# Scores of the first attention from raw x and centred weights, in a four-layer hybrid block on one core

## The chip, the cores and the metric

The kernel runs on one core of a Trainium2 chip. The metric is the time of one execution on the device in microseconds (us), lower is better. The engines are TensorE (PE; its weight loads are PEld), VectorE (DVE), ScalarE (ACT), GpSimd (POOL) and SyncE (SP), each with its own instruction queue that is worked off in order; they meet at semaphores.

## What is computed

Input x is 8 sequences of 512 tokens of 128 features, float32. Four layers follow, each x = x + f(layernorm(x)): an additive attention (a), a top-2 mixture of experts, a windowed attention with rotary positions (b), and the mixture of experts again. Only the first is touched:

```python
x = x + _L0_attn_a_ref(_layernorm(x, axis=-1), Wl, Wr, att_l, att_r, Wf, ln_gamma, ln_beta)

fl = (h @ Wl.T).reshape(b, n, H, HD).transpose(0, 2, 1, 3)
fr = (h @ Wr.T).reshape(b, n, H, HD).transpose(0, 2, 1, 3)
sl = jnp.einsum('bhnd,d->bhn', _leaky(fl), att_l[0])
sr = jnp.einsum('bhnd,d->bhn', _leaky(fr), att_r[0])
score = (sl[:, :, :, None] + sr[:, :, None, :]) / TEMPER
p = jax.nn.softmax(score, axis=-1)
ctx = jnp.einsum('bhnm,bhmd->bhnd', p, fr)
y = h + ctx.transpose(0, 2, 1, 3).reshape(b, n, d) @ Wf.T
return layernorm(y) * ln_gamma + ln_beta
```

`sl` does not depend on the softmax's axis and falls out, so the kernel needs only `sr`: 8 heads by 8 sequences, 64 rows of 512 scores, and one context per sequence and head.

## The kernel before

x lies in SBUF as 32 tiles of 128 tokens (128 partitions, the tokens) by 128 features; a group is one sequence, 4 tiles. Every engine's program is written out by hand, with semaphores; loops over groups have two groups per turn, with buffers used in turn.

Loading: SP issues the first two quarters of x (`X_CUTS`, semaphores `x_in[0]` and `x_in[1]`), ScalarE the first pack of constants (`const_in`: identity, the head mask, the attention vector, WrT) and then the second half of x (`x_in[2]`). SP waits for that and issues the second and third pack.

First attention, score stage. VectorE takes the statistics of each tile (`tile_stats`, L849), then `make_rstd` (L870 to L896) gets mean and reciprocal deviation of one half of the tiles at a time: three sums, three more, a shift, a subtraction and three Newton rounds, small operations of 128 by 16 each of which waits for the one before; `between(k)` puts other work between its steps. For the first half that is the second half's statistics, for the second half the first normalised groups. Three constants stand between (L949 to L951: the centring matrix identity minus 1/128, a bf16 copy, and the attention vector spread over the heads); TensorE starts when the last is done. `norm` (L914) writes xn = (x - mean) * rstd into a buffer of two groups, 4 instructions a group, and behind group g + 2 the leaky maximum of group g.

Per group then: ScalarE copies xn to `h`, which the context and the residual need (L668); TensorE transposes xn (4 instructions, L1305); ScalarE copies the transpose to SBUF (`xnT`, L671); TensorE multiplies by WrT (L1342, 128 by 512, two instructions); ScalarE writes 0.01 times the product (L680) and VectorE the maximum of both (L957), the leaky function; TensorE multiplies that by the attention vector, placed by GpSimd in the columns of that sequence (`attb`, L554), and adds it to the 64 score rows in bank 4 (L1338). TensorE's order in a turn is: transposes of group g, scores of g - 3, projection of g - 1.

After the last score: VectorE takes the maximum (L962), ScalarE the exponential with its sum (L685), VectorE the reciprocal (L964) and the scaling of the 64 by 512 weights (L966); TensorE transposes them (L1347) and multiplies them with `h` (L1358). GpSimd adds beta to x meanwhile (L561, eight additions of 128 by 512), released by the last score. The context, the output projection, the layernorm of y and the other three layers follow.

## Time and profile before

| | us |
|---|---|
| median of 3 runs | 849.73 |
| lowest, highest | 848.01, 852.43 |
| the profiled execution | 850.68 |
| its span, first to last instruction | 848.9 |
| TensorE, VectorE, ScalarE, GpSimd busy | 639.6, 452.5, 469.5, 496.8 |
| mean granted clock of TensorE, as a share of 2.4 GHz | 0.848 |

```profile
span 848.9 us, 17768 instructions
...
PE   2842775978787606958999999999967597888850
...
DVE  6559571211111167967999999999757121111114
...
PEclk9955556999998956978999999999985699999985
```

One digit is a fortieth of the span (21.2 us): the engine's busy share in tenths, and the clock that was granted to TensorE, in tenths of full speed. The score stage of the first attention fills the first two digits.

### The profile page before, as it was taken

How to read it: one execution, taken by the hardware profiler on the slowest of the kernel's cores; microseconds unless marked ns; L12 is line 12 of the kernel's file. 1: busy time of each engine (PE TensorE's matmuls, PEld its weight loads, DVE VectorE, ACT ScalarE, POOL GpSimd, SP SyncE). 2: the span in 40 equal slices, each digit the busy share in tenths (PEclk: the TensorE clock that was granted, in tenths of full speed). 3: DMA queues.
4: the chain of work that ended last, by engine and by line, in shares of the span. 5: the costliest groups of instructions: out<-in, count | busy, mean ns of one | idle time of the engine just before them, and what ended most of it. 6: DMA issues, size and time to landing. Idle time of an engine off the chain costs nothing.

```text
span 848.9 us, 17768 instructions
## 1 busy us (share of the span) xinstructions
PE 639.6 (75%) x5348; PEld 451.7 (53%) x5348; DVE 452.5 (53%) x1360; ACT 469.5 (55%) x1131; POOL 496.8 (59%) x524
## 2 busy tenths in 40 slices
PE   2842775978787606958999999999967597888850
PEld 1232643755565403536777777777664375555540
DVE  6559571211111167967999999999757121111114
ACT  1406452755454304849988898989756153333320
POOL 0050007777777501978888897888700677777750
PEclk9955556999998956978999999999985699999985
DMA  5000041222222260363333322232002123222219
GB/s 203 0 1 1 1 150 47 78 78 75 78 78 75 66 223 0 120 211 114 98 94 83 86 86 80 81 86 56 1 1 100 45 62 95 75 78 78 75 45 295
DMA packets 50641, 69.95 MB, mean 82 GB/s; under 512 B 7856, under 2 KB 37808, under 8 KB 50480
## 3 DMA queue, kind: packets, MB, share of 16 engines
q1 hardware_dynamic: 41744, 51.37, 19.1%
q0 software_dynamic: 8192, 16.92, 6.8%
q10 hardware_dynamic: 672, 1.25, 0.5%
q8 instruction: 16, 0.26, 0.1%
q14 instruction: 17, 0.14, 0.1%
HBM read 48.47 MB, written 21.04 MB: 82 GB/s over the span
## 4 chain that ended last, share of the span: by engine, by line
POOL 36%; issue 21%; PE 18%; DMA 9%; DVE 9%; SPq 3%; ACT 2%; POOLq 1%; ACTq 1%; DVEq 0%
POOL sb_results L645 14%; POOL sb_results L581 11%; POOL y_dram L590 9%; PE bank L1408 4%; PE ps_s L1430 3%; DMA sb_w2b<-in_w 2%; PE ps_s L1322 2%; DMA y_dram<-sb_results,sb_yrow_i 2%; DMA sb_results<-y_dram 2%; SPq L500 1%; DMA qk_dram<-sb_results 1%; POOL sb_vd L629 1%; PE ps_s L1315 1%; DVE sb_stat L849 1%; POOL sb_vp L628 1%
## 5 line engine op out<-in xcount | busy, mean ns | idle before, releaser
L581 POOL DMA_INDIRECT sb_results<-xn_dram,sb_token_i x128 | 122.5, 957 | 158.5 <-DVE sb_token_i L1134 120.1
L645 POOL TENSOR_TENSOR sb_results<-sb_results,sb_pack_third 128x512 f32<-128x512 f32 x128 | 162.8, 1280 | 33.2 <-ACT sb_results L815 32.8
L821 ACT ACTIVATE sb_results<-ps_s,sb_nm 128x128 f32<-128x128 f32 x512 | 147.6, 385 | 14.3 <-DVE sb_nm L1242 11.2
L590 POOL DMA_INDIRECT y_dram<-sb_results,sb_yrow_i x128 | 125.1, 977 | 45.4 <-issue 37.5
L751 ACT ACTIVATE sb_results<-ps_s 128x512 f32<-128x512 f32 x96 | 57.3, 597 | 167.5 <-PE ps_s L1430 167.5
L1430 PE MATMUL ps_s<-sb_xs,sb_w1b 128*128 128x512 f32 x192 | 109.1, 713 | 40.9 <-DMA sb_w2b<-in_w 38.6
L1438 PE MATMUL bank<-sb_w2b,sb_results 128*128 128x128 f32 x1024 | 120.1, 275 | 0.0
L1438 PEld LDWEIGHTS bank<-sb_w2b,sb_results 128*128 128x128 f32 x1024 | 117.2, 192 | 1.4 <-issue 1.0
L1238 DVE COPY_PREDICATED ps_s<-sb_causal,ps_s 128x256 f32<-128x256 int32 x256 | 97.1, 423 | 17.8 <-PE ps_s L1480 16.5
L1150 DVE TENSOR_TENSOR sb_both<-sb_results,sb_chosen 128x8 f32<-128x8 f32 x32 | 5.5, 171 | 178.5 <-PE ps_s L1417 178.5
L1242 DVE TENSOR_REDUCE sb_nm<-ps_s 128x2 f32<-128x256 f32 x256 | 95.9, 417 | 0.0
L1480 PE MATMUL ps_s<-sb_kb,sb_hw 73*128 73x256 bf16 x512 | 81.3, 280 | 12.7 <-ACT sb_results L821 9.4
L1430 PEld LDWEIGHTS ps_s<-sb_xs,sb_w1b 128*128 128x128 f32 x192 | 40.8, 228 | 85.3 <-issue 67.3
L815 ACT ACTIVATE sb_results<-bank 128x512 f32<-128x512 f32 x128 | 80.2, 626 | 5.7 <-PE bank L1490 5.2
L1490 PE MATMUL bank<-sb_pack_first,sb_results 128*128 128x128 f32 x512 | 78.3, 275 | 0.4 <-ACT sb_results L821 0.4
L1164 DVE TENSOR_TENSOR sb_results<-bank,sb_sw 128x512 f32<-128x512 f32 x32 | 22.1, 692 | 89.6 <-issue 63.7
L1480 PEld LDWEIGHTS ps_s<-sb_kb,sb_hw 73*128 73x128 bf16 x512 | 43.4, 99 | 35.8 <-ACT sb_results L821 22.7
L1490 PEld LDWEIGHTS bank<-sb_pack_first,sb_results 128*128 128x128 f32 x512 | 60.8, 143 | 2.9 <-issue 0.9
L1508 PE MATMUL bank<-sb_results,sb_vp 128*32 128x128 f32 x1024 | 54.5, 285 | 1.2 <-POOL sb_results L645 0.2
L1508 PE MATMUL bank<-sb_results,sb_vd 128*32 128x128 f32 x1024 | 51.6, 273 | 0.0
L617 POOL TENSOR_TENSOR sb_results<-sb_results 128x512 f32<-128x512 f32 x16 | 20.4, 1299 | 46.7 <-ACT sb_results L788 46.7
L751 ACT ACT_TABLE_LOAD x32 | 41.1, 1283 | 0.6
(169 smaller groups left out, 976.2 us busy)
## 6 DMA issues: line engine op xcount, KB each, us to landing
sb_hw<-qk_dram SPq DMA_DIRECT2D x32, 288.0 KB
sb_kb<-qk_dram SPq DMA_DIRECT2D x288, 32.0 KB
sb_results<-y_dram SPq DMA_DIRECT2D x12, 512.0 KB, 8.4
qk_dram<-sb_results SPq DMA_DIRECT2D x8, 768.0 KB, 5.5
xn_dram<-sb_hw SPq DMA_DIRECT2D x8, 520.0 KB, 4.0
sb_w1b<-in_w SPq DMA_DIRECT2D x16, 256.0 KB, 2.7
sb_w2b<-in_w SPq DMA_DIRECT2D x16, 256.0 KB, 3.4
sb_results<-xn_dram,sb_token_i POOLq DMA_INDIRECT x128, 2.5
```

The costliest lines, as they stand in the source:

```text
L581: pool.indirect_dma_start(xg[:, k, j, :], None, xn_dram[n], bass.IndirectOffsetOnAxis(ap=token_i[:, s:s + 1], axis=0))\
L590: pool.indirect_dma_start(y_dram[n], bass.IndirectOffsetOnAxis(ap=yrow_i[:, s:s + 1], axis=0), ys[:, k, j, :], None).then_inc(y_out[r][k], 16)
L645: pool.tensor_tensor(pTc[:, s % LANES].rearrange("p (k q) -> p k q", q=P), pT[:, s % LANES].rearrange("p (k q) -> p k q", q=P), C["causal_ ...
L751: act.activation(hid[:, c], bank[1 + c], ACT.Gelu).then_inc(gelu_done[r], 1)
L821: ins = act.activation(pb[:, s0 % LANES, k, :], ps_s[s0 % 2][:, 2 * k * P:(2 * k + 1) * P], ACT.Exp, bias=nm[:, s0 % 2, k:k + 1])
L1238: dve.copy_predicated(pair[:, :, 0, :], causal[:].unsqueeze(1).broadcast_to([P, 2, P]), pair[:, :, 1, :])\
L1242: dve.tensor_reduce(nm[:, par, 2 * half:2 * half + 2], sc[:, 2 * half:2 * half + 2, 0, :], AX_X, ALU.max, negate=True).then_inc(nm_ready, 1)
L1430: pe.matmul(bank[1 + c], w1b[:, u, c * P:(c + 1) * P], xs[:, k % 2], start=True, stop=True)\
L1438: ins = pe.matmul(bank[5 + k % 2][:, j * D:(j + 1) * D], hid[:, c, j * P:(j + 1) * P], w2b[:, u, c, :], start=(c == 0), stop=(c == FC - 1))
L1480: ins = pe.matmul(ps_s[s % 2][:, 2 * k * P:(2 * k + 2) * P], qb[0:KR1, q, k, j * P:(j + 1) * P], kb[0:KR1, q, k, j * P:(j + 2) * P], start ...
L1490: ins = pe.transpose(bank[4 + s % 2][:, k * P:(k + 1) * P], pb[:, s % LANES, k, :], ident[:])
L1508: ins = pe.matmul(bank[6 + q % 2][k * VC:(k + 1) * VC, j * P:(j + 1) * P], v[:, q % 2, j, k, :], share[:, s % LANES, k * P:(k + 1) * P], s ...
```

## The change

Normalising x before the projection is replaced by two facts: centring x's features can be done by the weights (centre times WrT), and a positive factor per token passes through the leaky function and the score product, so that it can be applied to the score rows. TensorE centres WrT by one product, ScalarE copies it (`wrc`), and the transposes take raw x as soon as it is loaded. The reciprocal deviation is written out by VectorE once per token tile, sequence and head (`rep_of`), turned by four products into the layout of the score rows (bank 5), copied to SBUF (`scale_of`, which lies in the buffer of xn) and multiplied with the scores into `scored`; maximum and exponential read that. `h` is written from x directly: groups 0 and 1 by ScalarE, 2 to 7 by VectorE, between the maxima. The three constants go ahead of the statistics. The leaky maxima 0 and 1 stand between the steps of the first half's deviation, 2 and 3 between those of the second half's, 4 to 7 behind h of groups 2, 3, 5 and 7. The loops over groups are written out.

```diff
--- before.py
+++ after.py
@@ -180,6 +180,8 @@
         negms = sb("negms", [P, TILES])
         xn = sb("xn", [P, 2, GT, D])
         xnT = sb("xnT", [P, 2, GT * P])
+        scored, scale_of = (xn[:, k].rearrange("p j d -> p (j d)") for k in range(2))
+        rep_of = scale_of[:, 0:GT * GROUPS * HA].rearrange("p (j r) -> p j r", j=GT)
         hw = sb("hw", [P, TILES, D + TOPK])
@@ -204,6 +206,7 @@
         raw_lg = bank[2][:, 0:TILES * E].rearrange("p (t e) -> p t e", e=E)
         centre = sb("centre", [P, P])
         rwc = sb("rwc", [P, E])
+        wrc = sb("wrc", [P, D])
         top = sb("top", [P, TOPK, TILES])
         pick = sb("pick", [P, TOPK, TILES, E])
         best = sb("best", [P, TILES])
@@ -288,7 +291,7 @@
         dve_chain = [sem(f"dve_chain{k}") for k in range(5)]
         stat_done = sem("stat_done")
         spacer = {e: sem("spacer_" + e) for e in ("pool", "act", "dve")}
-        xn_ready = sems("xn_ready", 4)
+        xn_ready = {2: sem("xn_ready2")}
         h_kept = {r: sem(f"h_kept{r}") for r in (0, 1, 3)}
         xn_out = {r: sem(f"xn_out{r}") for r in (1, 3)}
         xT_ready = sems("xT_ready", 4)
@@ -319,6 +322,10 @@
         lg_ready = {r: sem(f"lg_ready{r}") for r in (1, 3)}
         centre_made = sem("centre_made")
         rw_centred = sem("rw_centred")
+        wr_centred = sem("wr_centred")
+        wrc_ready = sem("wrc_ready")
+        x_normed = sem("x_normed")
+        scale_ready = sem("scale_ready")
         rw_ready = sem("rw_ready")
         took_ready = {r: sem(f"took_ready{r}") for r in (1, 3)}
         rank_ready = {r: sem(f"rank_ready{r}") for r in (1, 3)}
@@ -663,26 +670,30 @@
             def copy_xn(r, g, u):
-                if r == 0:
-                    hold(xn_ready[r], g + 1)
-                    act.activation(h[:, bass.ds(g * GT, GT), :], xn[:, u], ACT.Copy).then_inc(h_kept[r], 1)
                 act.wait_ge(xnT_read[r], g + 1)
                 act.wait_ge(xT_ready[r], g + 3)
                 act.activation(xnT[:, u], bank[u], ACT.Copy).then_inc(xnT_ready[r], 1)
-            def additive(g, u):
-                if have(g, 0):
-                    copy_xn(0, g, u)
-                if have(g, 1):
-                    hold(sr_done, g)
-                    hold(fr_ready, g + 2)
-                    act.activation(leaky[:, 1 - u], bank[2 + (1 - u)], ACT.Copy, scale=0.01).then_inc(fr_scaled, 1)
-            by_group(act, additive, 1)
+            act.wait_ge(wr_centred, 1)
+            act.activation(wrc[:], bank[5][:, 0:D], ACT.Copy).then_inc(wrc_ready, 1)
+            for g in range(GROUPS + 1):
+                if g < GROUPS:
+                    copy_xn(0, g, g % 2)
+                if g >= 1:
+                    G = g - 1
+                    hold(sr_done, G + 1)
+                    act.wait_ge(fr_ready, G + 3)
+                    act.activation(leaky[:, G % 2], bank[2 + G % 2], ACT.Copy, scale=0.01).then_inc(fr_scaled, 1)
+                if g in (5, 7):
+                    H = (5, 7).index(g)
+                    act.wait_ge(x_normed, 1)
+                    for t in range(H * GT, (H + 1) * GT):
+                        ins = act.activation(h[:, t, :], x[:, t, :], ACT.Identity, bias=negms[:, t:t + 1],
+                                             scale=rstd[:, t:t + 1])
+                    ins.then_inc(h_kept[0], 1)
             act.wait_ge(a_dve, 1)
-            act.activation(pa[0:HAB, :], bank[4][0:HAB, :], ACT.Exp, bias=nmax[0:HAB, :],
+            act.activation(pa[0:HAB, :], scored[0:HAB, :], ACT.Exp, bias=nmax[0:HAB, :],
                            accum_out=psum_row[0:HAB, :]).then_inc(a_act, 1)
             act.wait_ge(a_pe, 1)
             act.activation(paT[:, 0:GT * HAB], bank[5][:, 0:GT * HAB], ACT.Copy).then_inc(a_act, 1)
@@ -901,35 +912,12 @@
                 s = slice(half * TILES // 2, (half + 1) * TILES // 2) if half < 2 else slice(0, TILES)
                 dve.scalar_tensor_tensor(negms[:, s], mean[:, s], -1.0, rstd[:, s], ALU.mult, ALU.mult).then_inc(a_dve, 1)
-            def norm(r, post, lag, ln):
-                def body(g, u):
-                    if have(g, 0):
-                        if later(g):
-                            dve.wait_ge(xT_ready[r], g + 1)
-                            dve.wait_ge(h_kept[r], g - 1)
-                        for j in range(GT):
-                            t = g * GT + j
-                            ins = dve.tensor_scalar(xn[:, u, j, :], flat(x[:, tile(t), :]), mean[:, tile(t)],
-                                                    rstd[:, tile(t)], ALU.subtract, ALU.mult)
-                        ins.then_inc(xn_ready[r], 1)
-                    if have(g, lag):
-                        post(g - lag, (u - lag) % 2)
-                def first_groups(k):
-                    if k % 4 == 0:
-                        body(k // 4, k // 4 % 2)
-                make_rstd(ln, 1, first_groups)
-                with dve.Fori(HALF // 2, GROUPS // 2) as i:
-                    for u in range(2):
-                        body(i * 2 + u, u)
-                for g in range(GROUPS, GROUPS + lag):
-                    body(g, g % 2)
+            dve.wait_ge(consts_made, 6)
+            dve.wait_ge(const_in, 16)
+            dve.tensor_scalar(centre[:], C["ident"][:], 1.0 / D, None, ALU.subtract).then_inc(centre_made, 1)
+            dve.tensor_scalar(attpad[:, GROUPS * HA - HA:GROUPS * HA], C["head_of"][:], attr[:, 0:1], None, ALU.mult)\
+                .then_inc(consts_made, 1)
+            dve.tensor_copy(before_bf[:], C["before"][:]).then_inc(consts_made, 1)
             for c, (t0, t1) in enumerate(X_CUTS[:2]):
                 dve.wait_ge(x_in[c], 16)
                 for t in range(t0, t1):
@@ -940,26 +928,47 @@
                 if k == 0:
                     dve.wait_ge(x_in[2], 16)
                 tile_stats(x, TILES // 2 + k)
+                if k in (2, 8):
+                    leaky_part((2, 8).index(k))
+            def leaky_part(G):
+                dve.wait_ge(fr_scaled, G + 1)
+                dve.tensor_tensor(leaky[:, G % 2], leaky[:, G % 2], bank[2 + G % 2], ALU.max).then_inc(leaky_ready, 1)
             make_rstd(LN_X, 0, second_half)
+            s = slice(0, TILES // 2)
+            dve.scalar_tensor_tensor(negms[:, s], mean[:, s], -1.0, rstd[:, s], ALU.mult, ALU.mult).then_inc(x_normed, 1)
             for t in range(TILES - 2, TILES):
                 tile_stats(x, t)
-            dve.wait_ge(consts_made, 6)
-            dve.wait_ge(const_in, 16)
-            dve.tensor_scalar(centre[:], C["ident"][:], 1.0 / D, None, ALU.subtract).then_inc(centre_made, 1)
-            dve.tensor_copy(before_bf[:], C["before"][:]).then_inc(consts_made, 1)
-            dve.tensor_scalar(attpad[:, GROUPS * HA - HA:GROUPS * HA], C["head_of"][:], attr[:, 0:1], None, ALU.mult)\
-                .then_inc(consts_made, 1)
-            def leaky_part(G, u):
-                dve.wait_ge(fr_scaled, G + 1)
-                dve.tensor_tensor(leaky[:, u], leaky[:, u], bank[2 + u], ALU.max).then_inc(leaky_ready, 1)
-            norm(0, leaky_part, 2, LN_X)
+            def keep_h(g):
+                for t in range(g * GT, (g + 1) * GT):
+                    ins = dve.tensor_scalar(h[:, t, :], x[:, t, :], mean[:, t:t + 1], rstd[:, t:t + 1],
+                                            ALU.subtract, ALU.mult)
+                ins.then_inc(h_kept[0], 1)
+            def more_leaky(k):
+                if k in (1, 9):
+                    leaky_part((1, 9).index(k) + 2)
+            make_rstd(LN_X, 1, more_leaky)
+            dve.tensor_copy(rep_of[:].rearrange("p j (b h) -> p j b h", h=HA),
+                            rstd[:].rearrange("p (b j) -> p j b", j=GT).unsqueeze(3).broadcast_to([P, GT, GROUPS, HA]))                .then_inc(x_normed, 1)
+            for g in range(2, GROUPS):
+                keep_h(g)
+                if g in (2, 3, 5, 7):
+                    leaky_part((2, 3, 5, 7).index(g) + 4)
             ch = new_chain()
+            dve.wait_ge(scale_ready, 1)
+            ch.did(dve.tensor_copy(scale_of[0:HAB, :], bank[5][0:HAB, :]))
+            ch.settle()
             dve.wait_ge(sr_done, GROUPS + 2)
-            dve.tensor_reduce(nmax[0:HAB, :], bank[4][0:HAB, :], AX_X, ALU.max, negate=True).then_inc(a_dve, 1)
+            ch.did(dve.tensor_tensor(scored[0:HAB, :], bank[4][0:HAB, :], scale_of[0:HAB, :], ALU.mult))
+            ch.settle()
+            dve.tensor_reduce(nmax[0:HAB, :], scored[0:HAB, :], AX_X, ALU.max, negate=True).then_inc(a_dve, 1)
             dve.wait_ge(a_act, 1)
             ch.did(dve.reciprocal(prec[0:HAB, :], psum_row[0:HAB, :]))
             ch.settle()
@@ -1310,7 +1319,10 @@
                 u = g % 2
                 if g >= 2:
                     pe.wait_ge(xnT_ready[r], g - 1)
-                pe.wait_ge(y_added if r == 1 else x_added, g + 1)
+                if r == 0:
+                    pe.wait_ge(x_in[min(g // 2, 2)], 16)
+                else:
+                    pe.wait_ge(y_added if r == 1 else x_added, g + 1)
                 for j in range(GT):
                     ins = pe.transpose(bank[u][:, j * P:(j + 1) * P], x[:, g * GT + j, :], ident[:])
                 ins.then_inc(xT_ready[r], 1)
@@ -1328,20 +1340,31 @@
             pe.matmul(bank[4][0:HAB, :], zeros[:, 0:HAB], zeros[:, :], start=True, stop=True)
             pe.sem_inc(sr_done, 2)
-            def additive(g, u):
-                if have(g, 0):
-                    transposed(0, g, u)
-                if have(g, 3):
-                    pe.wait_ge(attb_ready, g - 2)
-                    pe.wait_ge(leaky_ready, g - 2)
-                    pe.matmul(bank[4][0:HAB, :], attb[:, 1 - u], leaky[:, 1 - u], start=False, stop=True,
+            pe.wait_ge(centre_made, 1)
+            pe.matmul(bank[5][:, 0:D], centre[:], W["WrT"][:], start=True, stop=True).then_inc(wr_centred, 1)
+            for g in range(GROUPS + 3):
+                if g < GROUPS:
+                    turn_raw(0, g)
+                if g == GROUPS - 1:
+                    pe.wait_ge(x_normed, 2)
+                    for j in range(GT):
+                        ins = pe.matmul(bank[5][0:HAB, j * P:(j + 1) * P],
+                                        rep_of[:, j], ident[:], start=True, stop=True)
+                    ins.then_inc(scale_ready, 1)
+                if g >= 3:
+                    G = g - 3
+                    pe.wait_ge(attb_ready, G + 1)
+                    pe.wait_ge(leaky_ready, G + 1)
+                    pe.matmul(bank[4][0:HAB, :], attb[:, G % 2], leaky[:, G % 2], start=False, stop=True,
                               skip_group_check=True).then_inc(sr_done, 1)
-                if have(g, 1):
-                    pe.wait_ge(xnT_ready[0], g)
-                    pe.matmul(bank[2 + (1 - u)], W["WrT"][:], xnT[:, 1 - u], start=True, stop=True).then_inc(fr_ready, 1)
-            by_group(pe, additive, 3, first=4)
+                if 1 <= g <= GROUPS:
+                    G = g - 1
+                    if G == 0:
+                        pe.wait_ge(wrc_ready, 1)
+                    pe.wait_ge(xnT_ready[0], G + 1)
+                    pe.matmul(bank[2 + G % 2], wrc[:], xnT[:, G % 2], start=True, stop=True).then_inc(fr_ready, 1)
             pe.wait_ge(a_dve, 2)
             for j in range(GT):
                 ins = pe.transpose(bank[5][:, j * HAB:(j + 1) * HAB], pa[0:HAB, j * P:(j + 1) * P], ident[0:HAB, 0:HAB])
```

## Rows read from the trace of the kernel before

**Rows 1.** Stretches: us, busy us (instructions) per engine, granted clock, DMA share, GB/s

```profile
0.00:15.00 15.00, 0.14 (x1) 0.17 (x2) 8.79 (x57) 0.16 (x1) 1.50 (x11) 1.00 0.78 262
...
44.00:46.00 2.00, 0.68 (x4) 0.50 (x4) 0.86 (x1) 0.36 (x1) 2.00 (x3) 0.74 0.00 0
```

**Rows 2.** Timeline, VectorE to 15 us: start, duration, engine, line, operation [idle before, releaser]

```profile
5.54 3.19 DVE L849 BATCH_NORM_STATS2 sb_stat<-sb_x 128x6 f32<-128x128 f32 x16 [5.54 <-DMA sb_x<-in_x]
...
9.78 0.29 DVE L849 BATCH_NORM_STATS2 sb_stat<-sb_x 128x6 f32<-128x128 f32 x1 [0.64 <-DMA sb_x<-in_x]
...
10.69 0.16 DVE L883 TENSOR_SCALAR sb_seed<-sb_vareps 128x16 int32<-128x16 int32 x1
...
14.12 0.21 DVE L949 TENSOR_SCALAR sb_centre<-sb_pack_first 128x128 f32<-128x128 f32 x1
...
14.38 0.23 DVE L951 TENSOR_SCALAR sb_attpad<-sb_pack_first 128x8 f32<-128x8 f32 x1
...
14.80 1.15 DVE L914 TENSOR_SCALAR sb_xn<-sb_x,sb_mean,sb_rstd 128x128 f32<-128x128 f32 x4
```

**Rows 3.** Timeline, TensorE and ScalarE from 14 to 19 us

```profile
14.86 1.94 PE L1328 MATMUL bank<-sb_zeros 128*64 128x512 f32 x2 [14.86 <-DVE sb_attpad L951]
...
16.07 1.28 ACT L668 ACT_TABLE_LOAD   x1 [14.68 <-DVE sb_xn L914]
...
16.73 2.33 PE L1305 MATMUL ps_s<-sb_pack_first,sb_xn 128*128 128x128 f32 x8
...
18.85 1.92 PE L1342 MATMUL ps_s<-sb_xnT,sb_pack_first 128*128 128x512 f32 x2
```

**Rows 4.** Chain that ended last, 19 to 42 us: start, duration, engine, tile, line

```profile
19.06 1.72 PE ps_s L1342 x2
...
22.84 1.12 DVE sb_xn L914 x4
24.09 0.63 PE ps_s L1305 x4
24.72 1.00 PE bank L1338 x2
25.73 1.06 PE ps_s L1342 x2
...
40.91 1.06 PE bank L1338 x2
```

**Rows 5.** Timeline behind the last score, 42 to 45 us

```profile
41.99 0.68 DVE L962 TENSOR_REDUCE sb_nmax<-bank 64x1 f32<-64x512 f32 x1 [1.23 <-PE bank L1338]
42.11 10.01 POOL L561 TENSOR_TENSOR sb_x<-sb_x,sb_pack_second 128x512 f32<-128x512 f32 x8 [3.23 <-PE bank L1338]
...
43.33 1.25 POOL L561 TENSOR_TENSOR sb_x<-sb_x,sb_pack_second 128x512 f32<-128x512 f32 x1
...
43.70 1.16 DVE L966 TENSOR_SCALAR sb_pa<-sb_pa,sb_prec 64x512 f32<-64x512 f32 x1
```

**Rows 6.** DMA issues: count, KB each, median us from issue to landing

```profile
sb_pack_third<-in_pack_third SPq DMA_DIRECT2D x1, 1472.0 KB, 6.1
...
sb_pack_first<-in_pack_first ACTq DMA_DIRECT2D x1, 196.5 KB, 4.0
```

**Rows 7.** Groups by line elsewhere (busy us, mean ns, idle before): 128-column products; h tiles

```profile
L1438 PE MATMUL bank<-sb_w2b,sb_results 128*128 128x128 f32 x1024 | 120.1, 275 | 0.0
...
L719 ACT ACTIVATE sb_hw<-sb_x,sb_negms,sb_rstd 128x128 f32<-128x128 f32 x32 | 12.7, 483 | 2.5 <-DVE sb_negms L902 2.5
```

**Rows 8.** Groups by line and shape, 14 to 43 us

```profile
L957 DVE TENSOR_TENSOR sb_leaky<-sb_leaky,ps_s 128x512 f32<-128x512 f32 x8 | 5.5, 687 | 9.0 <-ACT sb_leaky L680 9.0
...
L671 ACT ACTIVATE sb_xnT<-ps_s 128x512 f32<-128x512 f32 x8 | 4.7, 589 | 0.1
...
L668 ACT ACTIVATE sb_hw<-sb_xn 128x512 f32 x6 | 3.8, 627 | 1.2 <-DVE sb_xn L914 1.2
...
L554 POOL COPY sb_attb<-sb_attpad 128x64 f32 x8 | 2.3, 284 | 34.6 <-PE bank L1338 21.0 <-PEq L1329 13.3 <-issue 0.2
```

## The prediction, made before the change was run

> **What bounds the kernel now.** I read the stretches first [rows 1]. In the first 15 us TensorE does one instruction, while VectorE is busy for 8.79 and the DMA engines deliver x. So the first attention's score stage has a head without TensorE. The head is VectorE's [rows 2]: 16 tile statistics from 5.54, the first half's deviation from 8.76, with the second half's statistics between its steps, then three constants from 14.12, and the first normalised tile at 14.80. TensorE begins at 14.86 and gets its first transpose at 16.73 [rows 3]. Behind the head the chain is TensorE almost without a break until the last score [rows 4]: per group four transposes (0.63), a score product (1.00) and a projection (1.06), about 2.6 us. The last score ends at S = 41.97, and from there the kernel is one dependent chain: maximum, exponential, reciprocal, scaling, transposes [rows 5]. Whatever moves S moves the rest, as nothing behind it is tied to a fixed time: the largest pack is issued behind the second half of x, at 10 us, and takes 6.1 us [rows 6].
>
> **What starts earlier.** The transposes now take raw x. x arrives in quarters at 5.54 and (same length of transfer) about 7, and the second half at 9.78; the first pack is there at 0.75 + 4.0 = 4.75 [rows 2, 6]. The three constants come first on VectorE: 0.39 us from 4.75 on, before x is there, so they cost nothing and take 0.39 off the way to 14.80. TensorE needs them (0.25 us from attpad's end to its start before [rows 2, 3]) and starts at 5.45 instead of 14.86.
>
> **TensorE, first groups, at the slow level.** The durations, not the clock column, tell the level here: the zero product took 1.94, eight transposes 2.33, the first projection 1.92 in the row and 1.72 on the chain, against 1.06 later [rows 3, 4]. They ran at 1.2 GHz, and the level of 2.4 was there behind that projection, some 6 us after TensorE began. I take the same again: zero product 5.45 to 7.4; centred weights 0.5 (such a product of 128 columns takes 0.235 at the high level, 512 of them 120.1 us in pairs of instructions [rows 7], so twice that) to 7.95; transposes of groups 0 and 1 at 1.1 each, to 9.1 and 10.2; projection 0 at 1.6 to 11.8. Copying the centred weights on ScalarE (0.2 to 0.4, done by 8.3) lies under the transposes. The table load of 1.28 stood behind the wait for xn [rows 3]; even if it stands behind the new wait, the weights are there at 9.6, ahead of 10.2: nothing.
>
> **VectorE becomes the longer queue.** ScalarE scales projection 0 until 12.5, so the first leaky maximum, put behind three of the second half's statistics, makes VectorE wait from 10.76 to 12.55, a new stall of 1.8 us. Queued behind it are the rest of both deviations, six normalisations and seven maxima; TensorE waits for the maxima. Then, without further idleness: maximum 0.65; the steps from the seed on with the last statistics, 3.4 (10.69 to 14.12 before [rows 2]), with one maximum between, 0.65, and the negated means, 0.1: 17.4; the second half's first six steps 0.6, twelve more at 0.2 (2.4; a step shows 0.17 and a gap), two maxima 1.3: 21.7. The replicated deviation (256 columns) costs between 0.2 (128 columns, the centring row [rows 2]) and 0.7 (512, a maximum [rows 8]); I take 0.3, as 256 lies nearer to the first in rate: 22.0. Six groups of h at 1.05 (0.26 per tile, from four tiles in 1.12 [rows 4]) are 6.3, four maxima 2.7 [rows 8]: 31.0. Two waits come in, 0.8 in all: the maximum of group 5 and, above all, that of group 6 (28.3, where VectorE is ready at 27.6) wait for TensorE's projections (below). The last maximum ends at 31.8.
>
> **TensorE beside it.** From 11.8, with 2.4 GHz: transpose 2, projection 1, transpose 3, score 0, projection 2 end at 16.1 (0.6 + 1.1 + 0.55 + 1.0 + 1.05). Three full rounds of 2.6 to 24.0; transpose 7 to 24.6; the four new products that turn the deviation (0.24 each) to 25.5, where the deviation has been ready since 22.0, so the wait put ahead of score 4 and projection 6 costs only their own 0.9; score 4 and projection 6 to 27.6; score 5 and projection 7 to 29.6; score 6 to 30.6. Score 7 waits for the last maximum: 31.9 to 32.95. So S falls from 41.97 to 32.95: **9.0 us**. TensorE has 1.3 us to spare and VectorE is late last. The copy of the scale rows (0.69, as a maximum) starts when the last maximum is done and ends at 32.5, under score 7; were that cover gone it would cost 0.7.
>
> ScalarE loses eight copies of xn to h (0.63 each [rows 8]) and gets two groups of h at 1.56 (32 tiles took 12.7 [rows 7]). The first, from 22.05 to 23.6, stands ahead of the copy of group 6, needed at 25.5; the second, from 28.3 to 29.9, ahead of the last scaling, done at 30.5 with VectorE asking at 31.1. Both hide, with 0.6 to spare. Its wait for the means (17.4) costs nothing at 22. GpSimd's eight small copies keep their place behind the scores. Writing the loops out adds instructions but no waits; I price it at zero, between -0.2 and +0.3 (the issue gaps on the chain are 0.02 to 0.14).
>
> **The multiplication and what follows.** It adds 0.71 between S and the maximum (0.69 and a 0.02 gap, as the leaky maxima of the same width [rows 8]), and the exponential reads SBUF, +0.03 by the 0.63 and 0.60 of the two ScalarE copies [rows 8]. But the scaling of the weights by the reciprocal took 1.16 for 512 columns where four tiles of 128 took 1.12 with four fixed costs [rows 4, 5]. It began at 43.70, inside the second of GpSimd's eight additions, and ended at 44.86, 0.28 after the third was due (43.33 + 1.25 = 44.58). I read that as waiting for the end of the addition. The additions start 0.14 after S in both kernels, so that end is S + 2.61. The scaling was asked at S + 1.73 and would now be at S + 2.47: still before, so it ends at S + 2.89 as before, and the multiplication is free by 0.14 us.
>
> The Trainium skill says of this (SBUF — State Buffer, Who interferes with whom) that VectorE and GpSimd share a port pair as an exclusive lock, and that the later one waits for the other's whole instruction. The trace agrees: the 1.16 us end where the next addition would have begun, plus 0.28. By that rule the multiplication costs 0 or one addition; by a plain slowing under contention it would cost 0.74.
>
> **The sum.** The profiled execution took 850.68 us (span 848.9); 850.7 - 9.0 = 841.7. The median of the runs shown is 849.73, 0.95 lower, so a median of the changed kernel may stand near 840.7; I keep 841.7.
>
> **Rivals.**
> *The scaling misses the end of the second addition.* With only 0.14 us of margin, a slower exponential or an earlier start of GpSimd puts it behind the third, S + 3.86 + 0.28, 1.25 later than forecast: 842.9. A slowing without a lock gives 842.4. Chance 0.28.
> *VectorE's queue is longer than I have it.* Six groups of h pay for GpSimd's copies between them (0.28 each by their row [rows 8], 1.7 in all), the first maximum comes 1 us later (projection 0 behind a later rise), and the replicated copy takes 0.7: S about 3 later, gain 6: 844.7. Against it: the xn tiles took 1.12 with those same copies running. Chance 0.12.
> *The clock does not rise: slower.* The place is the loop. At the slow level a group costs 1.1 + 1.94 + 1.72 = 4.8 us; eight from 7.95, with 2.4 for the new products and stalls, end S at 48.7 instead of 41.97, so 857.4. Since each slow microsecond wastes about a half, and 1.3 are spare, the change turns to a loss once the rise comes more than 20 us after 11.5. For it: the head has pauses that the old one had not. Against: the old one rose after the same run of zero product, eight transposes and one projection, and stayed up through the pause of VectorE's making before 24.09. Chance 0.04.
> *The gain is given back later.* The clock fell at about 45.0, three us after S (0.74 over 44 to 46 [rows 1]), and must rise again for the stages behind. Shifted by 9 us, such edges may fall otherwise: by the three us that one took, each can cost or give about 1.5, since slow work takes twice the time. Four against the change at once leave 845.7 or more. Chance 0.05.
> *It does not start early*: something else holds TensorE until 14, no gain. The rows show no such wait. Chance 0.01.
>
> **How the numbers follow.** Forecast 0.50, the rivals 0.28, 0.12, 0.04, 0.05, 0.01. A measurement of this kernel tells about 0.5%, 4.25 us, from no change; so faster is everything below 845.5: 0.50 + 0.28 + 0.10 of the third = 0.88. Same: 0.02 of the third, 0.04 of the given-back and 0.01 = 0.07. Slower: 0.05. The range: low, 841.7 less 0.95 (the profiled run's distance), less 0.8 where the clock rises before projection 0, and less 1.5 for one lucky edge: 838.4. High: the longer queue with one bad edge, 846.2.
>
> **What would show it.** TensorE's first product at 5.4 to 5.6; first maximum at 12.5 after an idle stretch on VectorE of 1.5 to 2 us; last score ending at 32 to 34, released by VectorE's last maximum and not by ScalarE; the multiplication at 0.69 right behind; the scaling of the weights about 0.4 us long, ending 2.9 after S (if 4.1, the first rival); four products of 0.24 near 25. Wrong would be: score products of 1.9 us after 15 us, a VectorE wait for scaled projections of over 3 us in all, or a gap of more than 0.3 us at the turn of the deviation.

## The result, and the profile after

| us | before | changed |
|---|---|---|
| median (runs) | 849.74 (6) | 840.58 (6) |
| lowest, highest | 848.01, 852.84 | 838.64, 845.79 |
| the profiled execution, its span | 850.68, 848.9 | 845.44, 843.6 |

The ratio is 0.9896, with a 95% interval of 0.9865 to 0.9927: 6.2 to 11.5 us less. Beside the last experiments it was measured once more: 0.9904 (0.9871 to 0.9937). The profiled execution of the changed kernel is one of its slower ones; where it lost time is told below. S is, as in the prediction, the time at which the last score product ends.

The stretches, in the columns of [rows 1]:

```profile
0.00:15.00 15.00, 9.51 (x27) 4.80 (x28) 7.51 (x43) 5.11 (x9) 1.97 (x13) 1.00 0.78 266
44.00:46.00 2.00, 2.00 (x10) 2.00 (x11) 0.02 (x1) 0.00 (x0) 0.28 (x3) 0.50 0.00 0
```

TensorE now works 9.51 of the first 15 us, where it did 0.14. The timeline of the head, all engines, against [rows 2, 3]:

```profile
2.31 1.28 ACT L678 ACT_TABLE_LOAD   x1 [0.92 <-issue]
...
5.49 1.94 PE L1340 MATMUL bank<-sb_zeros 128*64 128x512 f32 x2 [5.49 <-DVE sb_before_bf L920]
...
9.86 2.04 PE L1366 MATMUL ps_s<-sb_xnT,sb_wrc 128*128 128x512 f32 x2
...
12.56 0.69 DVE L937 TENSOR_TENSOR sb_leaky<-sb_leaky,ps_s 128x512 f32<-128x512 f32 x1 [1.92 <-ACT sb_leaky L686]
...
21.70 0.29 DVE L957 COPY sb_xn<-sb_rstd 128x256 f32<-128x256 f32 x1
```

and of the chain that ended last, against [rows 4]:

```profile
12.56 0.69 DVE sb_leaky L937
...
18.21 0.60 DVE sb_leaky L937
18.81 0.14 issue
18.95 1.04 PE bank L1359 x2
...
21.05 0.44 PE ps_s L1327 x4
21.48 1.00 PE bank L1359 x2
22.49 1.06 PE ps_s L1366 x2
23.54 0.44 PE ps_s L1327 x4
23.98 1.02 PE bank L1352 x8
...
26.95 0.61 ACT sb_leaky L686
27.58 0.69 DVE sb_leaky L937
28.27 2.05 DVE sb_hw L947 x8
30.32 0.60 DVE sb_leaky L937
30.93 0.14 issue
31.06 1.06 PE bank L1359 x2
```

The chain starts on VectorE, at the first maximum, crosses to TensorE at 18.95, and comes back to VectorE at the maximum of group 6. The last score ends at S = 32.12 instead of 41.97, released by VectorE, with TensorE idle for 1.09 us ahead of it. The timeline behind S, against [rows 5]:

```profile
32.21 0.68 DVE L969 TENSOR_TENSOR sb_xn<-bank,sb_xn 64x512 f32<-64x512 f32 x1 [0.70 <-PE bank L1359]
...
34.68 1.56 DVE L975 TENSOR_SCALAR sb_pa<-sb_pa,sb_prec 64x512 f32<-64x512 f32 x1
...
34.71 2.66 POOL L568 TENSOR_TENSOR sb_x<-sb_x,sb_pack_second 128x512 f32<-128x512 f32 x2
...
36.30 0.69 PE L1370 MATMUL bank<-sb_pack_first,sb_pa 64*128 64x64 f32 x4 [4.19 <-DVE sb_pa L975]
```

The scaling ends at S + 4.12; before it was S + 2.89. So of the 9.85 us that S came earlier, 1.23 go in the scaling, and the transposes of the weights start 8.62 us earlier (36.30, was 44.92). The medians moved by 9.2, and in the second measurement by 8.7, so the head accounts for the change within the interval. The single profile doesn't show as much at its end: its span is 5.3 shorter (see the last step of the section on why the prediction held).

### The profile page after: what moved, and what is told of

It reads as the page before. It is cut to its first block, busy times and chain, and to the rows that moved or that the text cites. A ratio compares the mean times of both kernels' runs of the same rounds, so it can differ in the third digit from the quotient of the medians.

```text
span 843.6 us, 17696 instructions
## 1 busy us (share of the span) xinstructions
PE 642.1 (76%) x5358; PEld 457.9 (54%) x5358; DVE 452.4 (54%) x1356; ACT 468.8 (56%) x1132; POOL 496.6 (59%) x524
## 3 DMA queue, kind: packets, MB, share of 16 engines
q10 hardware_dynamic: 672, 1.25, 0.4%
## 4 chain that ended last, share of the span: by engine, by line
POOL 38%; issue 21%; PE 17%; DVE 9%; DMA 9%; SPq 3%; ACT 2%; POOLq 1%; ACTq 0%; DVEq 0%
POOL sb_results L652 13%; POOL sb_results L588 11%; POOL y_dram L597 10%; PE bank L1431 4%; PE ps_s L1334 3%; PE ps_s L1453 3%; DMA sb_w2b<-in_w 2%; DMA y_dram<-sb_results,sb_yrow_i 2%; DMA sb_results<-y_dram 2%; PE ps_s L1327 2%; DMA qk_dram<-sb_results 2%; SPq L507 1%; POOL sb_vd L636 1%; POOL sb_vp L635 1%; DVE sb_stat L860 1%
## 5 line engine op out<-in xcount | busy, mean ns | idle before, releaser
L832 ACT ACTIVATE sb_results<-ps_s,sb_nm 128x128 f32<-128x128 f32 x512 | 147.6, 385 | 13.9 <-DVE sb_nm L1251 11.5
L1453 PE MATMUL ps_s<-sb_xs,sb_w1b 128*128 128x512 f32 x192 | 106.4, 698 | 40.9 <-DMA sb_w2b<-in_w 38.6
L1503 PE MATMUL ps_s<-sb_kb,sb_hw 73*128 73x256 bf16 x512 | 80.1, 277 | 14.0 <-ACT sb_results L832 10.9
L675 ACT ACTIVATE sb_xnT<-ps_s 128x512 f32<-128x512 f32 x32 | 18.9, 593 | 43.6 <-PE ps_s L1327 31.8
```

The source lines that it names most:

```text
L832: ins = act.activation(pb[:, s0 % LANES, k, :], ps_s[s0 % 2][:, 2 * k * P:(2 * k + 1) * P], ACT.Exp, bias=nm[:, s0 % 2, k:k + 1])
L1453: pe.matmul(bank[1 + c], w1b[:, u, c * P:(c + 1) * P], xs[:, k % 2], start=True, stop=True)\
L1503: ins = pe.matmul(ps_s[s % 2][:, 2 * k * P:(2 * k + 2) * P], qb[0:KR1, q, k, j * P:(j + 1) * P], kb[0:KR1, q, k, j * P:(j + 2) * P], start ...
```

## The experiments

Besides S, the readings are the end of projection 0 (the product of the first group with the centred WrT) and the distance from that end to S. Projection 0 ran partly at the slow level, and its length changed from run to run, between 1.10 and 2.04 us in profiles of kernels whose head is alike up to there, and S with it. The kernel before has the same scatter: 1.92 with S at 41.97, 1.39 with S at 41.41. In the two profiles of the changed kernel the distance was 20.21 and 20.22. The first eight experiments were executed once each. Executions of one kernel lie 5 to 10 us apart (the changed kernel: 838.46 to 846.03), so for these eight only the traces are read.

**GpSimd's additions later.**

```diff
             pool.wait_ge(sr_done, GROUPS + 2)
+            pool.wait_ge(a_dve, 2)
```

> The changed kernel, with GpSimd's eight additions of beta held until the weights are scaled by the reciprocal. In the changed kernel that scaling began 2.56 us behind the last score's end S, took 1.56 and ended at S + 4.12. Theory (it waits for the end of a running addition): it now takes 0.5 to 0.65 and ends at about S + 3.1, so TensorE's transposes of the weights come 1.0 us earlier against S. Rival (the scaling is slow by itself, or slows in proportion while both run): 1.56 stays, or falls without ending at a boundary. Both: S itself within 0.2 of 32.1, the additions end at about 46 and nobody waits for them.

Timeline:

```profile
33.82 0.48 DVE L976 TENSOR_SCALAR sb_pa<-sb_pa,sb_prec 64x512 f32<-64x512 f32 x1
34.35 0.68 PE L1371 MATMUL bank<-sb_pack_first,sb_pa 64*128 64x64 f32 x4 [3.11 <-DVE sb_pa L976]
34.48 6.16 POOL L569 TENSOR_TENSOR sb_x<-sb_x,sb_pack_second 128x512 f32<-128x512 f32 x5 [6.72 <-DVE sb_pa L976]
```

S was 31.26 here (projection 0 took 1.10; the distance was 20.22), more than the 0.2 of the expectation off. The scaling took 0.48 instead of 1.56 and ended at S + 3.04: 1.08 us gained by keeping the additions out of its way. The eight additions took 9.83 together, against 10.01 in the changed kernel. There the third and fourth, between which the scaling has its turn, took 2.66, and the first two 2.48: GpSimd lost some 0.18 at that place too.

**The same in the kernel before.**

> The kernel before, with the same hold on the additions. Its scaling took 1.16 and ended at S + 2.89. Theory (waiting for the addition's end): 0.5 to 0.65, ending at S + 2.3, 0.5 to 0.6 earlier; less than in the changed kernel, because it had been asked for 0.83 earlier and met the end of the second addition. Rival (slowing in proportion): the same saving in both kernels.

```profile
43.16 0.48 DVE L967 TENSOR_SCALAR sb_pa<-sb_pa,sb_prec 64x512 f32<-64x512 f32 x1
```

S was 41.41, the scaling ended at S + 2.23: 0.66 gained (0.5 to 0.6 expected), not 1.08. The saving differs by what was left of the addition that it waited for, as waiting says and slowing in proportion doesn't.

**No multiplication.**

```diff
-            ch.did(dve.tensor_tensor(scored[0:HAB, :], bank[4][0:HAB, :], scale_of[0:HAB, :], ALU.mult))
-            ch.settle()
-            dve.tensor_reduce(nmax[0:HAB, :], scored[0:HAB, :], AX_X, ALU.max, negate=True).then_inc(a_dve, 1)
+            dve.tensor_reduce(nmax[0:HAB, :], bank[4][0:HAB, :], AX_X, ALU.max, negate=True).then_inc(a_dve, 1)
```

> The changed kernel without the multiplication of the score rows by the reciprocal deviation: maximum and exponential read the bare scores from PSUM, so the softmax is of unscaled scores; everything else, the additions too, is as it was. Theory (waiting for the addition's end): the scaling is asked for at S + 1.8, before the second addition ends at S + 2.6, and ends at S + 2.9: the multiplication's real price is 1.2 us, though it lasts 0.7. Rival (its price is its length): the scaling ends at S + 3.4.

```profile
33.09 1.08 DVE L973 TENSOR_SCALAR sb_pa<-sb_pa,sb_prec 64x512 f32<-64x512 f32 x1
```

With S at 31.27 it ended at S + 2.90, as in the kernel before to 0.01, and 1.22 earlier than with the multiplication, which lasts 0.68. Here the price of an operation was not its length but the wait that it fell into.

**First maxima later.**

```diff
-                if k in (2, 8):
-                    leaky_part((2, 8).index(k))
+                if k in (8, 13):
+                    leaky_part((8, 13).index(k))
```

> The changed kernel with the leaky maxima of groups 0 and 1 moved behind steps 8 and 13 of the first half's deviation, instead of 2 and 8, so that VectorE no longer waits 1.92 us for the first scaled projection. Theory (the head's wait is paid back later, since VectorE waits again for group 6 at 27.6 and TensorE's rounds set the rest): the 1.9 us of waiting goes, VectorE's first half ends at 15 instead of 16.9, but S moves by only 0.2 to 0.6. Rival (VectorE's queue is the bound from the first maximum on, so what it waits there is lost): S falls by 1.1, all of TensorE's pause before the last score.

```profile
12.74 0.67 DVE L937 TENSOR_TENSOR sb_leaky<-sb_leaky,ps_s 128x512 f32<-128x512 f32 x1
...
23.81 0.69 DVE L937 TENSOR_TENSOR sb_leaky<-sb_leaky,ps_s 128x512 f32<-128x512 f32 x1 [0.51 <-ACT sb_leaky L686]
27.18 0.69 DVE L937 TENSOR_TENSOR sb_leaky<-sb_leaky,ps_s 128x512 f32<-128x512 f32 x1 [0.62 <-ACT sb_leaky L686]
```

The first maximum no longer waits, but those of groups 5 and 6 do, 0.51 and 0.62. The distance fell from 20.2 to 19.90: 0.3 of the 1.92 us. In the changed kernel TensorE waited for VectorE once ahead of its last pause, for the maximum of group 2:

```profile
18.95 1.04 PE L1359 MATMUL bank<-sb_leaky,sb_attb 128*64 128x512 f32 x2 [0.31 <-DVE sb_leaky L937]
```

With the first maxima later this wait is gone, and it is the 0.3. So with the stall the chain runs on VectorE up to 18.8, as shown above, but the rest of the stall was slack: without it TensorE's rounds up to group 6, and then VectorE's two groups of h, set S.

**Constants behind the first statistics.** The three constants stand behind the first 16 tile statistics.

> The changed kernel with the three constants back behind statistics, the 16 of the first half of x, so that TensorE can't start at 5.5 but at about 9.3. Theory (the head without TensorE was the cost): projection 0 ends 3.5 to 4.2 us later, the first leaky maximum waits as much longer on VectorE, and S, 20.2 us behind the end of projection 0 in every run of the changed head so far, comes 3.3 to 4.2 us later. Rival (the rest of the change gives the gain, normalising being off the path): S moves by less than 1.

```profile
9.32 1.94 PE L1341 MATMUL bank<-sb_zeros 128*64 128x512 f32 x2 [9.32 <-DVE sb_before_bf L938]
...
15.44 0.69 DVE L931 TENSOR_TENSOR sb_leaky<-sb_leaky,ps_s 128x512 f32<-128x512 f32 x1 [4.70 <-ACT sb_leaky L686]
...
33.93 1.04 PE L1360 MATMUL bank<-sb_leaky,sb_attb 128*64 128x512 f32 x2 [1.08 <-DVE sb_leaky L931]
```

TensorE's start moved by 3.83, the end of projection 0 to 14.78 and S to 34.99, at the same distance of 20.21. Against the changed kernel's profile, whose projection 0 was the slowest, that is 2.9 later; against the two with a projection of 1.10, as here, 3.7. The first comparison alone would have called the expectation wrong. The start of TensorE is worth its full length.

This one execution took 849.24, as long as one of the kernel before beside it (849.39), though its S is 7.0 us earlier than in the profile before: the time was lost again in the last layer's routing, where its last score products were 7.6 earlier and the first gather 1.1 (see the table below).

The opposite experiment was not run: the kernel before with nothing but its three constants moved ahead. By its rows they take 0.39 of VectorE's way to the first normalised group, which ended at 15.95, and TensorE's transposes began at 16.73. So I estimate 0.4 to 1.2 us for it, a small part of the 9.85.

**h of four groups on ScalarE.**

```diff
-                if g in (5, 7):
-                    H = (5, 7).index(g)
+                if g in (4, 5, 6, 7):
+                    H = g - 4
...
-            for g in range(2, GROUPS):
+            for g in range(4, GROUPS):
                 keep_h(g)
-                if g in (2, 3, 5, 7):
-                    leaky_part((2, 3, 5, 7).index(g) + 4)
+                leaky_part(g)
```

> The changed kernel with h of groups 0 to 3 on ScalarE (behind its steps 4 to 7) and 4 to 7 on VectorE, each ahead of one maximum: two groups of about 1.05 us less for VectorE. Theory (VectorE's queue is late last, with TensorE 1.1 us behind it): TensorE's pause before the last score, 1.09 us, shrinks to 0.3 to 0.5, and S comes 0.6 to 0.9 earlier, 19.4 behind the end of projection 0. Rival (ScalarE's scaling becomes late instead): S the same or later, with VectorE waiting for ScalarE at the last maximum.

```profile
29.01 0.69 DVE L937 TENSOR_TENSOR sb_leaky<-sb_leaky,ps_s 128x512 f32<-128x512 f32 x1 [0.34 <-ACT sb_leaky L686]
...
29.85 1.04 PE L1358 MATMUL bank<-sb_leaky,sb_attb 128*64 128x512 f32 x2 [0.50 <-DVE sb_leaky L937]
```

The maxima of groups 4 to 7 each stand behind one group of h now. Distance 19.63, pause 0.50: 2.1 us of work less on VectorE gave 0.6, and the chain of the last projection, its scaling, maximum and score took over.

**Large products in the last routing.** Behind each group's router products of the last layer stand two products of 128 by 512 in bf16 that nobody reads.

```diff
+                if r in KEEP:
+                    for _ in range(2):
+                        pe.matmul(bank[3][:, :], before_bf[:], iota_bf[:].rearrange("p a b -> p (a b)")[:, 0:512], start=True, stop=True)
```

> The changed kernel with two further products of 128 by 512 in bf16, whose result nobody reads, behind each group's router products of the last layer. In the profiled runs the stretch from the last scores of the second attention to the last layer's first gather took 52.0 us where TensorE's granted clock fell some 32 us before... after the last scores' start by the clock's own count, and 54.4 and 58.4 where it fell 3.4 and 7 to 8 earlier; rounds of transposes and router products took 1.28 at the high level and 2.46 at the low one. Theory (the late loss is those rounds at the low level): with large products among them the level stays high through all eight, the stretch takes 52 to 53.5 whatever the phase, 5 us less than in the changed kernel's profile. Rival (the loss has another cause and the clock only goes with it): 54 to 60.

The stretch meant runs from the start of the last score products of the second attention to the last layer's first gather. (The expectation gives the fall of the clock by another origin, some 11 us later; counted in the stretches below it is 20.6 and 12.9 us after those products.) Stretches of the changed kernel's profile:

```profile
604.00:608.00 4.00, 3.69 (x33) 3.45 (x33) 3.00 (x19) 1.30 (x3) 0.00 (x0) 1.00 0.01 4
608.00:612.00 4.00, 3.56 (x21) 3.47 (x20) 1.35 (x5) 1.08 (x3) 0.00 (x0) 0.64 0.00 0
612.00:616.00 4.00, 4.00 (x21) 4.00 (x22) 1.73 (x12) 0.98 (x2) 0.00 (x0) 0.50 0.00 0
```

of the kernel before, at the same place in the program, some 12 us later in its execution:

```profile
620.00:624.00 4.00, 3.56 (x33) 3.47 (x32) 2.03 (x9) 1.57 (x4) 0.00 (x0) 1.00 0.00 0
624.00:628.00 4.00, 4.00 (x38) 3.96 (x38) 0.89 (x8) 1.50 (x3) 0.00 (x0) 1.00 0.00 0
628.00:632.00 4.00, 2.35 (x12) 2.01 (x11) 0.87 (x4) 3.43 (x9) 0.00 (x0) 0.58 0.00 0
```

and with the large products:

```profile
612.00:616.00 4.00, 3.93 (x36) 3.61 (x35) 2.58 (x13) 1.47 (x3) 0.00 (x0) 1.00 0.00 0
616.00:620.00 4.00, 4.00 (x34) 3.44 (x33) 0.00 (x0) 0.92 (x2) 0.00 (x0) 1.00 0.00 0
```

| kernel | level fell, us after the last score products | last score products to first gather, us |
|---|---|---|
| changed, first profile | 12.9 | 58.55 |
| constants behind | 13.0 | 58.47 |
| no multiplication | 13.1 | 58.34 |
| changed, second profile | 17.4 | 54.47 |
| additions later | 17.4 | 54.43 |
| h of four groups on ScalarE | 20.3 | 52.10 |
| before, with additions later | 20.3 | 52.06 |
| before | 20.6 | 52.04 |
| first maxima later | 20.7 | 52.03 |
| three together | 20.7 | 52.03 |
| with large products, four runs | 24.6 to 27.3 | 53.39 to 53.43 |

TensorE does 38 instructions in 4 us at the high level and 21 at the low one; a round takes 1.28 and 2.46. With the products the stretch took 53.39, as expected, and 53.4 in each of the three later runs that had them. In the ten profiles without them the stretch is the longer, the sooner the level fell. That shows that the late loss is the level in those rounds; it doesn't show why the level falls where it does.

**Products in both routings.** The large products now stand in the first layer's routing too, and 20 zero products (`WARM`) ahead of it. One wait comes with them, for the bf16 constants that the large products read.

```diff
+        KEEP = (1, 3)
+        WARM = 20
...
+            for _ in range(WARM):
+                pe.matmul(bank[7][:, :], zeros[:, 0:P], zeros[:, :], start=True, stop=True)
...
+                    pe.wait_ge(consts_made, 8 + 1 + GROUPS)
```

> As the run before, with the large products in the first layer's routing too (2 per group), and 20 products of zeros (fp32, 128 by 512, about 1 us each at the high level) in the 22 us in which TensorE has nothing to do before that routing. Its eight rounds take 2.46 us each at the low level in the kernel before and in the changed one. Theory (rounds are bound by TensorE at the low level): they take 1.5 to 1.9, and the time from the weights' transposes to the first gather, 83.1 us in the changed kernel, falls by 5 to 9. Rival (they are bound by VectorE's additions and the copies): under 2 us less, or more time if the zero products outlast the pause.

```profile
60.00:64.00 4.00, 3.27 (x8) 1.14 (x6) 4.00 (x11) 4.00 (x12) 0.00 (x0) 1.00 0.02 4
64.00:68.00 4.00, 0.10 (x1) 0.10 (x2) 4.00 (x13) 3.85 (x11) 0.00 (x0) 0.92 0.00 0
68.00:72.00 4.00, 3.77 (x17) 3.49 (x19) 4.00 (x13) 1.20 (x2) 0.00 (x0) 0.50 0.00 0
```

The weights' transposes to the first gather took 87.0 us instead of 83.1. So neither the expectation (5 to 9 less) nor its rival came out. The zero products ended at 63.3, the level fell at 67.3, half a microsecond ahead of the routing, and the large products then only lengthened rounds at the low level, from 2.46 to 3.2 us.

**Three edits together** (additions later, first maxima later, h on ScalarE):

> The changed kernel with the three edits that each moved its own place: additions later (1.08 us between the last score and the transposes of the weights), first maxima later (0.3 of S) and h of four groups on ScalarE (0.6 of S). Theory (they are links of one chain and add up): the last score 19.2 to 19.5 us behind the end of projection 0, transposes of the weights 3.1 behind S, 1.8 to 2.0 us less than the changed kernel; against the kernel before 10.4 us (8.6 + 1.8), ratio 0.988 with 0.985 to 0.991. Rival (the later stages' clock edges swallow it): the head shows the same in the trace, the time does not.

```profile
33.40 0.48 DVE L975 TENSOR_SCALAR sb_pa<-sb_pa,sb_prec 64x512 f32<-64x512 f32 x1
```

S at 30.84, distance 19.26, transposes of the weights at 33.93 = S + 3.09. Freed of the 0.47 by which projection 0 was shorter than in the changed kernel's second profile (36.44), that is 2.04 us earlier. Median 838.46 (834.87 to 844.57), ratio 0.9867 (0.9829 to 0.9904), beside 842.39 and 0.9904 for the changed kernel measured with it: the trace shows the two microseconds; the intervals overlap, so the execution times don't show them.

**With the products in the last routing as well.**

> The three edits and the large products in the last layer's routing. Theory (whatever the phase, that stretch then takes 53.4): the executions lie closer together than those of the changed kernel (838.6 to 845.8), and the median is below the run before by the share of executions in which the clock would have fallen early, 0 to 4 us. Rival: no difference, since the two products cost 1.4 us in the executions that needed none.

Median 839.13 (835.70 to 845.28), ratio 0.9874 (0.9839 to 0.9909). The stretch was 53.42, but the executions lie no closer together: 9.6 us, and 9.7 without the products. As the rival said, it made no difference that could be seen, so most of the spread comes from elsewhere. The profiles show one other place: from the first gather to the last score products they took between 476.7 and 480.2 us.

**With all products, 24 zero products.**

> The run before, with the large products in the first routing too, and 24 instead of 20 zero products ahead of it. With 20 they ended at 63.3, 4.6 us before the routing began, the clock fell at 67.7, and the products cost 5.3 us there. Theory (that pause let it fall): now they end within 1 us of the routing's start, its rounds run at the high level and take 1.5 to 1.9 instead of 2.46, and the transposes of the weights to the first gather take 75 to 79 us instead of 83; the time falls by 4 to 8. Rival (the level falls under short router products even with two large ones among them): 86 to 88 as with 20, and 3 to 5 us slower than the run before.

```profile
42.96 20.77 PE L1408 MATMUL bank<-sb_zeros 128*128 128x512 f32 x48
66.89 1.97 PE L1329 MATMUL ps_s<-sb_pack_first,sb_x 128*128 128x128 f32 x8 [3.17 <-ACT sb_rwc L717]
```

The zero products ended at 63.7, 3.2 us early, since TensorE had reached them earlier and was at the high level there. The level fell at 66.9, just as the routing began; the routing ran at the low level again, 87.7 us from the weights' transposes to the gather, and the median was 843.46, ratio 0.9909 (0.9883 to 0.9936), 4.3 above the kernel without them. My condition (an end within 1 us) was not met, so whether the first routing can be kept at the high level stays open.

**The changed kernel again.**

> The changed kernel as it is, on the chip and beside the runs of the three above. Theory: ratio to the kernel before 0.990, between 0.987 and 0.993; executions in two heaps some 5 us apart, by whether the clock falls early in the last layer's routing. Its profile shows the scaling of the weights ending 4.1 us behind the last score again.

Six executions: 838.46, 840.02, 841.71, 843.08, 843.87, 846.03. The ratio, 0.9904, is as expected; there are no two heaps. The scaling ended 4.12 us behind S again (34.83 + 1.56, S at 32.27).

## Why the prediction held, step by step

**The sum.** Forecast 841.7 from a gain of 9.0; the median was 840.58, inside the range of 838.4 to 846.2, on the forecast side. The gain at the weights' transposes was 8.62 against 9.0, and that closeness is luck in part: S came 0.83 earlier than forecast, and the scaling 1.23 later behind it, two errors of opposite sign. So is the closeness of the median, as the stages behind differ by several microseconds from one profile to the next (below).

**The head: right.** TensorE started at 5.49 (forecast 5.45), projection 0 ended at 11.91 (11.8), the first maximum began at 12.56 (12.55) after a wait of 1.92 (1.8), the deviations were done at 21.7 (21.7), the replicated one took 0.29 of the 0.3 assumed. Of these, the end of projection 0 is luck to the tenth: it took 2.04 where I had 1.6, and in the profiles of the same head it ended anywhere between 10.9 and 12.1. The run with the constants behind shows that the start of TensorE paid: 3.8 us of it gave 3.7. The table load moved ahead of everything, to 2.31; it was priced at nothing either way.

**TensorE's first rounds: too dear, and one wait missed.** I priced four transposes at 0.6, from the one chain row of 0.63, which follows a pause. In steady rounds they cost 0.44 on the chain, and a round 2.5 instead of 2.6. In the three full rounds this gave next to nothing: they ended 7.85 us behind projection 2 (7.9 forecast), since TensorE waited 0.31 for the maximum of group 2, a wait that I did not have. The time was won around them: projection 2 ended 3.8 behind projection 0 instead of 4.3, and the last transposes, the new products, score 4 and projection 6 took 3.4 instead of 3.6. So projection 6 ended at 26.93 instead of 27.6, VectorE waited 0.26 for group 6 instead of 0.7, and S came at 32.12 instead of 32.95. The four products of the deviation took 1.02 against 0.94.

**VectorE late last: right**, with a pause of 1.09 on TensorE (forecast 1.3). Two experiments bound it: the head's wait was worth 0.3, two groups of h 0.6.

**The multiplication: wrong.** The step that failed is its freedom "by 0.14 us". The first rival came true: the scaling took 1.56 in all seven profiles in which the multiplication and the additions stood as in the changed kernel. The scaling was asked for at S + 2.56, not 2.47: VectorE took up the score 0.09 behind S where I had 0.02, and the exponential took 0.72 instead of 0.68. The third addition began at 34.71, 0.03 after the row of the scaling starts, and the scaling ended 0.28 after 34.71 + 1.25, within 0.02 of where the rival put it (S + 4.14). The mechanism of the rival was right (three runs), its chance of 0.28, against 0.50 for the forecast, too low: a margin of 0.14 on a sum of five links, each read to 0.05, is nearer to even odds. Two details stay open. By the starts in the trace the scaling was 0.03 ahead of the addition that it waited for, too little to tell which was first. And of the 0.48 that it takes alone only 0.28 stand behind the addition's end; where the other 0.2 went no run shows.

The Trainium skill's rule (SBUF — State Buffer, Who interferes with whom), an exclusive lock of the shared port pair for the other's whole instruction, agrees with all four lengths: 0.48 alone, 1.16 and 1.08 against the second addition, 1.56 against the third. No run shows which port it is.

**Given back later: partly.** The span of the profiled execution fell by 5.3 only. By the starts in both timelines:

| start of | before | changed | difference |
|---|---|---|---|
| transposes of the weights | 44.92 | 36.30 | -8.62 |
| first routing | 78.88 | 70.30 | -8.58 |
| first gather | 128.33 | 119.43 | -8.90 |
| last score products | 608.00 | 596.21 | -11.79 |
| last layer's first gather | 660.04 | 654.76 | -5.28 |

Between the first gather and the last scores 2.9 were won, and 6.5 lost behind them, which is the low level in the last routing. I had put such an edge at 1.5 us (and by that price four of them would leave 847.7, not the 845.7 of the prediction). It was 6.5, since a fall in the middle of rounds that are bound by TensorE costs every round until the stage ends, not the length of one rise. Of the eight profiles with the new head and no large products, five had that stretch at 54.4 to 58.6 and three at 52.0 to 52.1; the two with the old head had 52.04 and 52.06. Two profiles are too few to tell whether the change makes the early fall more likely. Against it stands that the medians moved by as much as the head. The 2.9 won in between are no constant gain either: in the changed kernel's second profile they were 0.5 (479.2 us, against 479.7 before and 476.8 in the first). What makes them differ was not tried.

## What to carry to other kernels

A factor that is positive and per token can be moved behind a product and a leaky function, and what it frees is not its own time but the start of everything that waited for it: here VectorE's head of 9.4 us. Look afterwards at what the freed chain runs into: an operation of 0.68 us cost 1.22, because behind it a VectorE scaling met a GpSimd addition that was not urgent, and one line that holds the additions until then gave 1.08 us back. And when a margin is smaller than the sum of the reading errors of its links, give both sides about the same chance.

## What was not expected of the hardware

- The granted clock stood at 1.00 from the first microsecond, while the products ran at half rate until about 11 us: 2.04 us for projection 0 of the changed kernel against 1.02 for the next. The length of projection 0 differed from 1.10 to 2.04 between profiles with the same head, and moved S by as much as 0.9.
- TensorE's level fell from 2.4 to 1.2 GHz in the middle of uninterrupted work (in the changed kernel's second profile at 616.2 us, with TensorE busy for 4.00 of 4 us on both sides), when the work was transposes and products of 8 columns. With two products of 512 columns in each round it stayed at 1.00 until the rounds were over, in four profiles. With the same two it stayed at 0.50 in the first routing, in two.
- A stream of zero products raised the level and held it: with 20 of them it was at 0.50 from 44 to 46 us and at 1.00 from 48 on, and fell at 67.3, 4.1 behind their end; with 24 at 66.9, 3.2 behind.
- An operation of VectorE (0.48 us alone) that met GpSimd's additions ended 0.28 us behind the end of one of them each time, at lengths of 1.08, 1.16 and 1.56 us.
